# A macaron block: table entries read sixteen at a time, level products over all 128 columns, written order made anew

## The edit

`CHUNK` goes from 4 to 16, so that with the waves of 9, 16, 16, 8 and 22 tiles each table is read in 6 portions instead of 19 in each expert layer. The level products take all 128 query columns of a chunk instead of the 64 of the upper halves; the copy then picks the halves out of PSUM. The lists that say what comes when are written anew on all five engines; the calls in them stay the same in number.

```diff
-CHUNK = 4
+CHUNK = 16
...
         def g_level_tensor(pe, u, lv):
-            h, k, w = u % 2, u // 2, 1 << lv
+            h, k = u % 2, u // 2
...
-            qv = bufA[h][:, :].rearrange("p (c b two r) -> p c b two r", c=TILES, two=2, r=w)
             for c in range(TILES):
-                m = pe.matmul(gb(u, lv % 2)[:, c * 64:(c + 1) * 64], bufB[h][:, c * P:(c + 1) * P], qv[:, c, :, 1, :],
+                m = pe.matmul(gb(u, lv % 2)[:, c * P:(c + 1) * P], bufB[h][:, c * P:(c + 1) * P], bufA[h][:, c * P:(c + 1) * P],
                               start=True, stop=True)
             m.then_inc(s_lvl[h], 1)
...
                 m = dve.copy_predicated(halves(at[h][:, :], w // 2)[:, :, 1, :],
                                         masks[:, (lv - 1) * 256:lv * 256].rearrange("p (b r) -> p b r", r=w // 2),
-                                        gb(u, (lv - 1) % 2)[:, 0:256].rearrange("p (b r) -> p b r", r=w // 2))
+                                        halves(gb(u, (lv - 1) % 2)[:, :], w // 2)[:, :, 1, :])
...
             dve.tensor_copy(halves(at[h][:, :], P // 2)[0:P // 2, :, 1, :],
-                            gb(u, (LEVELS - 1) % 2)[0:P // 2, 0:256].rearrange("p (c r) -> p c r", c=TILES)
+                            halves(gb(u, (LEVELS - 1) % 2)[0:P // 2, :], P // 2)[:, :, 1, :]
                             ).then_inc(s_pred[h], 1)
...
             k_loads_sync(sp_)
-            for j in range(0, 2):
-                t_load_sync(sp_, 0, j)
-            t_weights_sync(sp_, 0, 0)
-            t_load_sync(sp_, 0, 2)
...
+            for j in range(0, 4):
+                t_weights_sync(sp_, 0, j)
+            for j in range(0, 9):
                 t_load_sync(sp_, 0, j)
...
-            t_load_sync(sp_, 1, 38)
-            t_weights_sync(sp_, 1, 35)
-            t_load_sync(sp_, 1, 39)
-            t_weights_sync(sp_, 1, 36)
+            for j in range(38, 40):
+                t_load_sync(sp_, 1, j)
+            for j in range(35, 37):
+                t_weights_sync(sp_, 1, j)
...
```

More of the change, by code:

```diff
@@ L1354, in _ @@
                 t_load_sync(sp_, 0, j)
-            t_weights_sync(sp_, 0, 10)
+            for j in range(10, 12):
+                t_weights_sync(sp_, 0, j)
             t_load_sync(sp_, 0, 15)
-            for j in range(11, 15):
+            for j in range(12, 14):
                 t_weights_sync(sp_, 0, j)
             t_load_sync(sp_, 0, 16)
[L1360 to L1363, removed]
+            for j in range(14, 17):
+                t_weights_sync(sp_, 0, j)
+            for j in range(17, 19):
                 t_load_sync(sp_, 0, j)
[L1365 to L1368, removed]
+            t_weights_sync(sp_, 0, 17)
+            for j in range(19, 21):
+                t_load_sync(sp_, 0, j)
+            for j in range(18, 21):
                 t_weights_sync(sp_, 0, j)
@@ L1371, in _ @@
                 t_load_sync(sp_, 0, j)
-            t_weights_sync(sp_, 0, 22)
+            t_weights_sync(sp_, 0, 21)
             t_load_sync(sp_, 0, 23)
-            for j in range(23, 25):
+            for j in range(22, 24):
                 t_weights_sync(sp_, 0, j)
@@ L1377, in _ @@
                 t_load_sync(sp_, 0, j)
+            t_weights_sync(sp_, 0, 24)
+            t_load_sync(sp_, 0, 26)
             t_weights_sync(sp_, 0, 25)
-            t_load_sync(sp_, 0, 26)
+            t_load_sync(sp_, 0, 27)
             t_weights_sync(sp_, 0, 26)
+            for j in range(28, 30):
+                t_load_sync(sp_, 0, j)
             for j in range(27, 29):
+                t_weights_sync(sp_, 0, j)
+            t_load_sync(sp_, 0, 30)
+            t_weights_sync(sp_, 0, 29)
+            for j in range(31, 33):
                 t_load_sync(sp_, 0, j)
[L1383 to L1389, removed]
             t_weights_sync(sp_, 0, 30)
@@ L1422, in _ @@
                 t_weights_sync(sp_, 0, j)
-            t_load_sync(sp_, 0, 48)
+            for j in range(48, 51):
+                t_load_sync(sp_, 0, j)
             t_weights_sync(sp_, 0, 49)
-            for j in range(49, 53):
-                t_load_sync(sp_, 0, j)
+            t_load_sync(sp_, 0, 51)
             t_weights_sync(sp_, 0, 50)
+            t_load_sync(sp_, 0, 52)
+            t_weights_sync(sp_, 0, 51)
             t_load_sync(sp_, 0, 53)
-            t_weights_sync(sp_, 0, 51)
+            t_weights_sync(sp_, 0, 52)
             t_load_sync(sp_, 0, 54)
-            for j in range(52, 54):
-                t_weights_sync(sp_, 0, j)
+            t_weights_sync(sp_, 0, 53)
             t_load_sync(sp_, 0, 55)
@@ L1478, in _ @@
                 t_load_sync(sp_, 1, j)
-            for j in range(4, 10):
+            for j in range(4, 9):
                 t_weights_sync(sp_, 1, j)
-            for j in range(9, 14):
+            for j in range(9, 11):
+                t_load_sync(sp_, 1, j)
+            t_weights_sync(sp_, 1, 9)
+            for j in range(11, 14):
                 t_load_sync(sp_, 1, j)
@@ L1491, in _ @@
             t_weights_sync(sp_, 1, 14)
[L1492 to L1495, removed]
+            for j in range(18, 20):
+                t_load_sync(sp_, 1, j)
+            for j in range(15, 17):
+                t_weights_sync(sp_, 1, j)
             t_load_sync(sp_, 1, 20)
@@ L1506, in _ @@
                 t_weights_sync(sp_, 1, j)
-            for j in range(25, 28):
+            for j in range(25, 27):
                 t_load_sync(sp_, 1, j)
             t_weights_sync(sp_, 1, 25)
-            for j in range(28, 30):
+            for j in range(27, 30):
                 t_load_sync(sp_, 1, j)
@@ L1543, in _ @@
             t_load_sync(sp_, 1, 47)
[L1544 to L1547, removed]
+            for j in range(44, 46):
+                t_weights_sync(sp_, 1, j)
+            for j in range(48, 50):
+                t_load_sync(sp_, 1, j)
             t_weights_sync(sp_, 1, 46)
@@ L1859, in _ @@
             r_bias_vector(dve, 5, 0)
-            e_hid_vector(dve, 3, 0, 1)
+            x_vector(dve, 0, 11)
             r_rank_vector(dve, 5, 0)
-            for s in range(11, 13):
-                x_vector(dve, 0, s)
+            x_vector(dve, 0, 12)
             q_par_vector(dve, 3, 1)
@@ L1866, in _ @@
             x_vector(dve, 0, 13)
+            r_slot_vector(dve, 5, 0)
             q_whole_vector(dve, 6, 1)
-            x_vector(dve, 0, 14)
-            r_slot_vector(dve, 5, 0)
-            x_vector(dve, 0, 15)
+            for s in range(14, 16):
+                x_vector(dve, 0, s)
             q_scale_vector(dve, 7, 1)
+            x_vector(dve, 0, 16)
             q_out_vector(dve, 6, 1)
-            x_vector(dve, 0, 16)
             q_whole_vector(dve, 7, 1)
-            for s in range(17, 19):
-                x_vector(dve, 0, s)
+            x_vector(dve, 0, 17)
+            e_hid_vector(dve, 3, 0, 1)
+            x_vector(dve, 0, 18)
             r_stats_vector(dve, 6, 0)
+            x_vector(dve, 0, 19)
+            q_out_vector(dve, 7, 1)
+            r_stats_vector(dve, 7, 0)
             e_add_vector(dve, 3, 0)
             table_vector(dve, 0, 2)
-            q_out_vector(dve, 7, 1)
-            x_vector(dve, 0, 19)
-            r_stats_vector(dve, 7, 0)
             r_mom_vector(dve, 3, 0)
@@ L1899, in _ @@
             e_hid_vector(dve, 5, 0, 0)
-            x_vector(dve, 0, 31)
+            for s in range(31, 33):
+                x_vector(dve, 0, s)
             table_vector(dve, 0, 3)
-            for s in range(32, 34):
+            for s in range(33, 35):
                 x_vector(dve, 0, s)
             taken_vector(dve, 0, 3)
-            x_vector(dve, 0, 34)
             e_hid_vector(dve, 5, 0, 1)
@@ L1913, in _ @@
             r_slot_vector(dve, 7, 0)
-            x_vector(dve, 0, 39)
+            for s in range(39, 41):
+                x_vector(dve, 0, s)
             table_vector(dve, 0, 4)
-            for s in range(40, 43):
+            for s in range(41, 44):
                 x_vector(dve, 0, s)
             away_vector(dve, 0)
+            x_vector(dve, 0, 44)
             r_start_vector(dve, 1)
-            for s in range(43, 46):
+            for s in range(45, 47):
                 x_vector(dve, 0, s)
             e_hid_vector(dve, 6, 0, 0)
-            for s in range(46, 49):
+            for s in range(47, 49):
                 x_vector(dve, 0, s)
             e_hid_vector(dve, 6, 0, 1)
-            for s in range(49, 75):
+            for s in range(49, 74):
                 x_vector(dve, 0, s)
             e_add_vector(dve, 6, 0)
-            for s in range(75, 77):
+            for s in range(74, 77):
                 x_vector(dve, 0, s)
@@ L1977, in _ @@
             r_mom_vector(dve, 0, 1)
+            g_stats_vector(dve, 6)
+            g_stats_vector(dve, 7)
             g_mom_vector(dve, 3)
@@ L2020, in _ @@
             r_rank_vector(dve, 2, 1)
+            e_hid_vector(dve, 1, 1, 1)
+            r_slot_vector(dve, 2, 1)
             x_vector(dve, 1, 1)
```

(309 more changed lines are left out.)

718 lines of the change are left out of this document (325 added, 393 removed).

## What the kernel has to compute

```python
x = x + 0.5 * quantized_ffn(layernorm(x)); x = x + rg_lru_block(layernorm(x)); x = x + 0.5 * quantized_ffn(layernorm(x))
x = x + 0.5 * experts(layernorm(x))
x = x + gated_recurrence(layernorm(x))
x = x + 0.5 * experts(layernorm(x))

def gated_recurrence(h):                       # state is 128 x 128 for each sequence
    q, k, g, v = h @ Wq + bq, sigmoid(h @ Wk + bk), sigmoid(h @ Wg + bg), h @ Wv + bv
    def step(state, xs):
        qi, ki, vi, gi = xs
        state = state * gi[:, :, None] + ki[:, :, None] * vi[:, None, :]
        return state, einsum('bk,bkv->bv', qi, state)
    return scan(step, 0, (q, k, v, g)) @ Wo + bo

def experts(x):                                # 8 routed experts, the best 2 of each token, 1 shared
    scores, idx = top_k(sigmoid(x @ Wr.T + rb), 2)
    return expert(x, shared) + sum of scores * expert(x, idx)
```

## The kernel as it stood

| | |
|---|---|
| median of 3 runs | 815.15 us |
| profiled execution, its own time | 814.19 us |
| its span in the trace | 812.4 us |
| PE busy, share of the span | 663.9 us, 82% |
| DVE busy | 514.2 us, 63% |
| ACT busy | 395.7 us, 49% |
| POOL busy | 384.3 us, 47% |
| mean granted clock of TensorE | 0.924 of full speed |
| level products (line 1172), 448 records | 70.3 us, mean 319 ns |

### One profiled run, no edit

One profiled execution on the slowest core, in us unless ns is written; L12 is line 12 of the kernel. 1 busy time (PEld: TensorE's weight loads), 2 busy tenths in 40 slices (PEclk: granted clock), 3 DMA queues, 4 the chain that ended last, 5 costly groups with the idle time before them and its releaser, 6 DMA issues.

```text
span 812.4 us, 14619 instructions
## 1 busy us (share of the span) xinstructions
PE 663.9 (82%) x4312; PEld 528.4 (65%) x4312; DVE 514.2 (63%) x1704; ACT 395.7 (49%) x975; POOL 384.3 (47%) x401
## 2 busy tenths in 40 slices
PE   2368999996889977988994799899999999887850
PEld 1234656553556776977982597777897998666850
DVE  6879878587887555553325976967864875642315
ACT  1277688984775533634550606236247324534530
POOL 3337245256455267677553402154634733574550
PEclk9987999998999999999998858879899999999985
DMA  9991000000312245666766100013443443346739
GB/s 339 412 411 73 1 1 1 1 18 23 95 53 82 66 139 145 193 176 193 208 197 175 49 1 1 1 41 99 124 129 102 121 122 99 113 129 188 240 113 298
DMA packets 73565, 100.98 MB, mean 124 GB/s; under 512 B 10416, under 2 KB 45104, under 8 KB 73232
## 3 DMA queue, kind: packets, MB, share of 16 engines
q1 hardware_dynamic: 64848, 82.21, 33.5%
q0 software_dynamic: 8640, 17.84, 6.0%
HBM read 61.79 MB, written 38.23 MB: 123 GB/s over the span
## 4 chain that ended last, share of the span: by engine, by line
PE 55%; DVE 10%; POOL 9%; issue 9%; DMA 6%; ACT 5%; SPq 4%; POOLq 0%; DVEq 0%; ACTq 0%
PE bank L971 11%; PE bank L1172 7%; PE bank L952 5%; POOL rows_by_expert L769 5%; PE bank L290 4%; PE bank L629 3%; PE bank L464 3%; PE bank L615 3%; PE bank L866 3%; PE bank L644 2%; PE bank L852 2%; PE bank L841 2%; DMA tin<-rows_by_expert 2%; PE bank L295 2%; SPq L1039 1%
## 5 line engine op out<-in xcount | busy, mean ns | idle before, releaser
L769 POOL DMA_INDIRECT rows_by_expert<-xx,sidx x128 | 125.2, 978 | 75.0 <-DVE xx L752 39.2
L971 PE MATMUL bank<-tint,twt 128*128 128x128 f32 x1136 | 155.7, 282 | 5.5 <-DVE thidt L1010 5.5
L971 PEld LDWEIGHTS bank<-tint,twt 128*128 128x128 f32 x1136 | 143.0, 198 | 6.8 <-DVE thidt L1010 6.4
L1021 POOL DMA_INDIRECT rows_done<-tout,tin x98 | 95.0, 969 | 102.7 <-ACT tout L994 82.0
L1010 DVE TENSOR_TENSOR thidt<-tsil,bank 128x256 f32<-128x256 f32 x142 | 58.9, 419 | 105.7 <-ACT tsil L989 75.8
L952 PE MATMUL bank<-e_dn,thidt 128*128 x568 | 92.1, 286 | 19.5 <-issue 13.7
L952 PEld LDWEIGHTS bank<-e_dn,thidt 128*128 128x128 f32 x568 | 78.6, 196 | 40.7 <-issue 40.6
L989 ACT ACTIVATE tsil<-bank 128x256 f32<-128x256 f32 x142 | 54.4, 383 | 88.7 <-PE bank L971 88.4
L982 ACT ACTIVATE tint<-bank 128x128 f32<-128x128 f32 x142 | 39.2, 276 | 91.2 <-PE bank L958 90.9
L1172 PE MATMUL bank<-bufA,bufB 128*128 128x64 f32 x448 | 70.3, 319 | 6.2 <-DVE at L1197 3.4
L1172 PEld LDWEIGHTS bank<-bufA,bufB 128*128 128x128 f32 x448 | 67.6, 235 | 9.1 <-DVE tseg L1194 5.9
(11 more groups left out here) (253 smaller groups left out, 1418.2 us busy)
## 6 DMA issues: line engine op xcount, KB each, us to landing
twt<-moe_gu SPq DMA_DIRECT2D x142, 256.0 KB
rows_by_expert<-tout SPq DMA_DIRECT2D x25, 715.0 KB, 19.6
tin<-rows_by_expert SPq DMA_DIRECT2D x142, 65.0 KB, 2.6
hid<-rows_done SPq DMA_DIRECT2D x24, 256.0 KB, 4.6
x<-x_in SPq DMA_DIRECT2D x4, 512.0 KB, 6.5
rows_by_expert<-xx,sidx POOLq DMA_INDIRECT x128
out<-x SPq DMA_DIRECT2D x8, 256.0 KB, 5.0
rows_done<-tout,tin POOLq DMA_INDIRECT x98
```

The costliest lines, as they stand in the source:

```text
L769: pool.indirect_dma_start(out=rows_by_expert, out_offset=bass.IndirectOffsetOnAxis(ap=sidx[h][:, k:k + 1], axis=0), in_=xx[h][:, r, t, :], ...
L971: m = pe.matmul(bank[UP_BANKS[p][j]][:, c * P:(c + 1) * P], weights[:, c * P:(c + 1) * P], tint[g % TURNS][:, :], start=True, stop=True)
L1021: pool.indirect_dma_start(out=rows_done, out_offset=bass.IndirectOffsetOnAxis(ap=dst, axis=0), in_=tout[:, g % RING, :], in_offset=None).t ...
```

## Expected

TensorE at about half clock was taken to bound the first units' lone recurrence. From 815.15 us, less 5.5 (clock), 5 (TensorE's reads) and 2 (SyncE's), plus 1.7 (columns), it forecast about 804 us, between 791 and 815.

## Measured

Change in run time: +1.1%.

The changed kernel takes 826.59 us against 818.2 us (medians of 10 runs each); the ratio is 1.0111 with a 95% interval from 1.0084 to 1.0139. The forecast was 804 us, between 791 and 815.

The account below looks back on a forecast made before the run.

Parts of the forecast that it names:

- TensorE reads its table 12 times instead of 38: Waits before the down product: 26 of 38 of 13.7 us is 9.4 us, about half on the path, saving 5 us.
- about 2 us: Last tiles' chain: SyncE's portions of up to 0.98 us fall from 6 to 2 per table, saving about 2 us.
- Doubling the columns costs almost nothing: Level products: 128 columns take 112 ns a record against 108 at full clock, costing at most 1.7 us.
- the clock rises: Recurrence levels: a busier TensorE may keep full clock until VectorE bounds, winning 5.5 of a possible 7.3 us.
- The net term: Recurrence levels: 5.5 us won by TensorE keeping full clock, less at most 1.7 us for the doubled columns.
- nothing would be won from 560 us on: Stretch from 560 us on: the clock is high already, so the wider level products win nothing there.
- The new written order can move several microseconds either way: Rewritten engine lists: a shift of several microseconds either way, as TensorE is nearly always busy from 560 to 670 us.
- The strongest way to the other side: Lone-stretch clock stays half, sixteen-entry portions cost four times four-entry ones, order makes TensorE wait: near 820 us; slower 0.12.

## Afterwards

### Why the prediction was wrong

**The main cause.** The table reads of sixteen entries made the kernel slower: with the changed kernel's portions put back to four, and the columns and the written order left new, it took 801.16 us instead of 826.59. That is 25.4 us for one constant. The same constant alone, in the kernel before, took 848.21 us against 817.84. It swallowed what the wider level products won (12.0 us alone: 805.81 against 817.84), and the sum of all came out 1.1% slower (826.59 us against 818.2, ratio 1.0111).

**"TensorE reads its table 12 times instead of 38", worth 5 us, and "about 2 us" for SyncE: the step that failed.** The prediction counted reads as if each had a price of its own: it took 26 of 38 of TensorE's waits as saved and half of that as time. It did name the doubt, that a portion of sixteen may take longer, but only as a part given back. The trace prices entries in all waves but the first: on SyncE 0.87 us for four and up to 3.49 for sixteen, on TensorE 1.0 and up to 4.07; the sums are 34.7 us before and 32.6 after on TensorE, 59.8 and 56.0 on SyncE. So 6% of the reading was saved, not two thirds. The long reads of the waves' first entries then cost more than four short ones for three reasons:
- A read of four (1.11 us) leaves TensorE idle for 0.60 us, since products begun before it run on for the first 0.67 us; one of sixteen (3.82 us) leaves it idle for 3.40, with the same 0.67 us covered. The four short ones for the same sixteen entries leave it idle for 2.1 us in all (0.60, 0.52, 0.52 and 0.49).
- After the long stop the granted clock was 0.51 for 5 us, and two tiles took 5.6 us instead of 2.9. After the short ones the products ran at full speed. Across the start of the last wave, the products of tiles 49 (its first) and 53 end 12.1 us apart with reads of sixteen and 6.7 with four: 2.8 us of the 5.4 are the longer stop, 2.6 what follows it, nearly all half clock. The later short reads take a part back: from tile 49 to tile 65 the difference is 4.1 us in this wave.
- At a wave's start SyncE makes two reads of 3.3 to 3.5 us each and issues no transfer meanwhile. TensorE waited 15.4 us for token rows, 13.1 with its own reads alone at four and 5.9 with all of them at four.

With TensorE alone put back to four the kernel took 809.38 us: 17.2 us are TensorE's long reads, 8.2 SyncE's. No run parts the 17.2 us into stop and clock. An estimate from the traces: TensorE's idle times that end behind its reads sum to 22.4 us with sixteen and to 12.4 with its reads at four, which is 10.0 us; and the time lost to the lower clock (one less the granted clock, times the span, on the mean of all executions) was 45.9 us and 38.3, so the clock is at most 7.6.

**"Doubling the columns costs almost nothing", and the clock rises: right, but sized too low.** Products of 128 columns took 112 ns a record at full clock, as forecast, and the granted clock in the levels of the first two units, which run alone, rose from 0.50 to 1.00 for most of the stretch. The net term was 3.8 us (5.5 less 1.7). With the wider products alone in the kernel before, it was 12.0 us, of which 7.6 stand in the stage of the first four units (79.2 us against 86.8). That VectorE would be the fuller engine there was right (busy 13.00 of 14 us), though the chain of waits still passes through TensorE, 1.14 us of products to a level. What was sized too low is the second pair of units and what follows: the first pair gained 3.3 us, where the forecast allowed up to 5.3, the second pair 4.3, where it took about 2, and the 15 us behind it another 1.7, where it took nothing. The forecast that nothing would be won from 560 us on was right: the lead of this run over the kernel before is 11.9 us at 553 us and 12.2 at the end. The other 2.6 us of that lead stand in the profiled executions before the recurrence starts, where nothing had been changed; their cause is open.

**"The new written order can move several microseconds either way": left open, and small.** At portions of four with the wide products, the old order took 805.81 us and the new one 801.16; their intervals against before (0.9804 to 0.9917 and 0.9746 to 0.9858) overlap, so a gain of the order is likely but not shown. It is not what made the kernel slower. How much the new order softens the long reads is open too: they cost 25.4 us in the new order with wide products and 30.4 in the old with narrow ones, and no run has the old order with both other parts.

**"The strongest way to the other side".** It named a portion of sixteen that costs four times one of four, which is what happened, but beside two things that did not: the clock stayed up where the levels run alone, and no run shows harm from the order. The side that came true had too small a chance (0.12), and the prediction set no price to the stop that a long read makes or to the clock behind it.

### What to carry to other kernels

Before fewer, larger reads are planned, look whether the instruction is paid by the call or by the entry: reads of several sizes in one trace show it, and here even the old trace had them (on SyncE 0.47 us for two entries and 0.87 for four in the later waves). Look at more than one place, too: in the first wave four took 0.30 us and one 0.28, which alone would have spoken for the call. On an engine that runs its stream in order, a wait in small pieces is partly hidden at each of them, while the same sum in one piece is hidden once: here 0.60 us were felt of a read of 1.11 us, and 3.40 of one of 3.82, with half clock behind it. And where a change has several independent parts, take one out at a time: here one part won 12.0 us alone and another lost 30.4 alone.

### What was not expected of the hardware

- A load of table entries into registers took about 0.22 us an entry on SyncE and 0.25 on TensorE, with hardly a fixed part: 0.47 us for two, 0.87 for four, 3.3 to 3.5 for sixteen on SyncE. The nine entries of the first wave were the exception: 0.30 us for four, 0.75 for all nine. Why is open.
- After a stop of 3.40 us in a stretch that had run at full clock, the granted clock was 0.51 over the 5 us that followed, though TensorE was busy for all of them.
- With products of 64 columns on end TensorE was busy all the time and still stood at 0.50 for 13 us (475 to 488 us of the kernel before); with 128 columns it kept 1.00 over most of the same stage while it was busy for less of it (11.45 of 14 us).
